# A graph layer's edge sort: three half-group row buffers, more tiles and node columns issued by SyncE

## What was changed

There are three buffers of half-groups in place of two. SP issues nine tiles, those of the batches in `ROW_BATCHES`, and nine columns of nodes; its program is a written list, `SP_PLAN`. VectorE multiplies the places of SP's tiles by the bytes of a row and puts them into `row_b`, so SP's DMAs take byte addresses from the register as they are. The node addresses are read back one column at a time into a ring of four. ScalarE (ACT) issues the loads of part 1's last two chunks. Batch 0 is turned and ranked within the count. The fetches of part 1 all stand ahead of mend 2, and VectorE's mend 2 ahead of its join. VectorE's loop over pairs of batches is unrolled. The last block of two columns becomes two of one, whose squares ScalarE sums as it makes them.

```diff
-ROW_HALVES = tuple(range(2, 15, 2))
+RING_H = 3
+REST_SLOT = N_HALVES % RING_H * HALF
+ROW_BATCHES = (5, 10, 15, 21, 26, 31, 36, 86, 92)
 ROW_T = BT - 1
 ROW_N = 32
 PIECES = P // ROW_N
-NODE_S = 4
+NODE_S = 9
+NODE_RING = 4
+ROW_RING = 4
 
...
-        ("join", 1, 0), ("mend", 2), ("join", 1, 1)]
...
+        ("mend", 2), ("join", 1, 0), ("join", 1, 1)]
...
              ("scatter", 8, 10), ("rest",), ("mend", 1), ("fetch", 0, NODE_S, NODE_S + 1), ("landed",), ("fetch", 0, NODE_S + 1, NODE_J),
-             ("fetch", 1, 0, EARLY_J), ("mend", 2), ("fetch", 1, EARLY_J, NODE_J), ("fetch", 2, 0, NODE_J)]
-
-BLOCKS = [4, 4, 4, 3, 3, 3, 2, 2]
+             ("fetch", 1, 0, NODE_J), ("mend", 2), ("fetch", 2, 0, NODE_J)]
+
+SP_PLAN = [('at', 0), ('get', 0), ('rows', 0, 0), ('rows', 0, 1), ('half', 3), ('rows', 0, 2), ('at', 1), ('rows', 0, 3),
+           ('get', 1), ('rows', 1, 0), ('rows', 1, 1), ('half', 4), ('at', 2), ('rows', 1, 2), ('get', 2), ('rows', 1, 3),
+           ('load', 0, 0), ('at', 3), ('rows', 2, 0), ('half', 5), ('get', 3), ('rows', 2, 1), ('rows', 2, 2),
+           ('rows', 2, 3), ('at', 4), ('rows', 3, 0), ('half', 6), ('get', 4), ('rows', 3, 1), ('rows', 3, 2),
+           ('rows', 3, 3), ('at', 5), ('half', 7), ('rows', 4, 0), ('get', 5), ('rows', 4, 1), ('node_at',), ('rows', 4, 2),
+           ('rows', 4, 3), ('half', 8), ('at', 6), ('rows', 5, 0), ('get', 6), ('rows', 5, 1), ('rows', 5, 2),
+           ('rows', 5, 3), ('half', 9), ('rows', 6, 0), ('rows', 6, 1), ('rows', 6, 2), ('rows', 6, 3), ('half', 10),
+           ('nodes', 0, 3), ('half', 11), ('nodes', 3, 7), ('half', 12), ('nodes', 7, 11), ('half', 13), ('nodes', 11, 15),
+           ('half', 14), ('nodes', 15, 19), ('half', 15), ('nodes', 19, 23), ('half', 16), ('nodes', 23, 27), ('half', 17),
+           ('at', 7), ('nodes', 27, 28), ('get', 7), ('nodes', 28, 29), ('load', 1, 0), ('load', 1, 1), ('rows', 7, 0),
+           ('half', 18), ('rows', 7, 1), ('rows', 7, 2), ('rows', 7, 3), ('at', 8), ('nodes', 29, 30), ('half', 19),
+           ('get', 8), ('nodes', 30, 31), ('rest',), ('rows', 8, 0), ('rows', 8, 1), ('rows', 8, 2), ('rows', 8, 3),
+           ('nodes', 31, 36), ('load', 2, 0), ('load', 2, 1)]
+
+BLOCKS = [4, 4, 4, 3, 3, 3, 2, 1, 1]
 blocks = [(sum(BLOCKS[:k]), sum(BLOCKS[:k + 1])) for k in range(len(BLOCKS))]
 NB = len(blocks)
 assert blocks[-1][1] == NODE_J
...
+        row_at = slot_i[0:1, 0:2 * P].bitcast(U32).rearrange("a (b p) -> a b p", p=P)
+        node_at = ramp_i[0:1, 0:NODE_RING * P].bitcast(U32).rearrange("a (b p) -> a b p", p=P)
...
+            def rows_moved(n):
+
+                moved = by_row(n, n % RING_H)
+                for k in range(PIECES if moved else 0):
+                    sp.wait_ge(row_out[n % RING_H][k], 16 * ROW_N * moved)
+
             def load_half(n):
 
-                g, h = n // 2, n % 2
-                if n >= 2:
-                    sp.wait_ge(scattered, (n - 1) * HALF)
-                if n - 2 in ROW_HALVES:
-                    for k in range(PIECES):
-                        sp.wait_ge(row_out[h][k], 16 * ROW_N * by_row(n - 2, h))
+                h, old = n % RING_H, n - RING_H
+                if old >= 0:
+                    sp.wait_ge(scattered, (old + 1) * HALF)
+                rows_moved(old)
                 w = HALF * BT * FE
                 sp.dma_start(rows[:, HALF * h:HALF * h + HALF, :, :].rearrange("p a b c -> p (a b c)"),
                              edge_main[:, n * w:n * w + w]).then_inc(rows_in[h], 16)
 
             load_half(0)
...
             def load_rest():
 
-                sp.wait_ge(scattered, N_BATCH - GB + 1)
-                sp.dma_start(rows[:, 0, 0:REST_T, :].rearrange("p a b -> p (a b)"),
+                sp.wait_ge(scattered, (N_HALVES - RING_H) * HALF + 1)
+                rows_moved(N_HALVES - RING_H)
+                sp.dma_start(rows[:, REST_SLOT, 0:REST_T, :].rearrange("p a b -> p (a b)"),
                              edges[P * MAIN:N_EDGES - TAIL, :].rearrange("(p t) f -> p (t f)", p=P)).then_inc(rest_in, 16)
-                sp.dma_start(rows[0:TAIL, 0, REST_T, :], edges[N_EDGES - TAIL:N_EDGES, :]).then_inc(rest_in, 16)
-
-            def store_places(n):
-
-                sp.wait_ge(place_ready, n * HALF + 1)
-                sp.dma_start(row_at_d[n % 2, :].rearrange("(p n) -> p n", n=1),
-                             place[:, n % 2 * HALF, ROW_T:ROW_T + 1]).then_inc(row_at_out, 16)
-
-            def load_places(n):
-
-                sp.wait_ge(row_at_out, 16 * by_row(n))
-                sp.dma_start(row_at[0:1, n % 2, :], row_at_d[n % 2:n % 2 + 1, :]).then_inc(row_at_in, 16)
-
-            def row_piece(n, k):
-
-                s = max(p for p in range(NP_) if FIRST[p] <= n * HALF)
-                flat = sorted_d[s].rearrange("(a n) f -> a (n f)", a=1)
+                sp.dma_start(rows[0:TAIL, REST_SLOT, REST_T, :], edges[N_EDGES - TAIL:N_EDGES, :]).then_inc(rest_in, 16)
+
+            def store_places(i):
+
+                sp.wait_ge(row_b_ready, i + 1)
+                sp.dma_start(row_at_d[i, :].rearrange("(p n) -> p n", n=1),
+                             row_b[:, i % ROW_RING:i % ROW_RING + 1]).then_inc(row_at_out, 16)
+
+            def load_places(i):
+
+                sp.wait_ge(row_at_out, 16 * (i + 1))
+                sp.dma_start(row_at[0:1, i % 2, :], row_at_d[i:i + 1, :]).then_inc(row_at_in, 16)
+
+            def row_piece(i, k):
+
+                b = ROW_BATCHES[i]
+                n = b // HALF
+                if k == 0:
+                    sp.wait_ge(row_at_in, 16 * (i + 1))
+                    sp.wait_ge(rows_in[n % RING_H], 16 * (n // RING_H + 1))
+                s = max(p for p in range(NP_) if FIRST[p] <= b)
+                flat = sorted_d[s].bitcast(U8).rearrange("(a n) f -> a (n f)", a=1)
                 _, at = nc.values_load_multi_w_load_instructions(
-                    row_at[0:1, n % 2, k * ROW_N:(k + 1) * ROW_N], engines=[mybir.EngineType.SP], min_val=0, max_val=P * M[s] - 1,
+                    row_at[0:1, i % 2, k * ROW_N:(k + 1) * ROW_N], engines=[mybir.EngineType.SP], min_val=0, max_val=(P * M[s] - 1) * 4 * FE,
                     skip_runtime_bounds_check_because="a place is a rank among the part's edges, below their number")
                 for r in range(ROW_N):
                     p = k * ROW_N + r
-                    sp.dma_start(flat[:, bass.ds(at[r] * FE, FE)], rows[p:p + 1, n % 2 * HALF, ROW_T, :]).then_inc(row_out[n % 2][k], 16)
+                    sp.dma_start(flat[:, bass.ds(at[r], 4 * FE)],
+                                 rows[p:p + 1, b % (RING_H * HALF), ROW_T, :].bitcast(U8)).then_inc(row_out[n % RING_H][k], 16)
 
             def node_places():
...
-                sp.dma_start(node_at[0:1, :, 0:NODE_P], node_at_d[:, 0:NODE_P].rearrange("(a j) p -> a j p", a=1)).then_inc(node_at_in, 16)
-                sp.wait_ge(node_at_in, 16)
-                sp.wait_ge(mend_out, 16)
-                sp.wait_ge(blank_out, 16 * NP_)
+                for j in range(NODE_RING):
+                    load_nodes(j)
+
+            def load_nodes(j):
+
+                sp.dma_start(node_at[0:1, j % NODE_RING, 0:NODE_P], node_at_d[j:j + 1, 0:NODE_P]).then_inc(node_at_in[j % NODE_RING], 16)
 
             def node_piece(i):
 
                 j, k = i // PIECES, i % PIECES
+                if i == 0:
+                    sp.wait_ge(mend_out, 16)
+                    sp.wait_ge(blank_out, 16 * NP_)
+                if k == 0:
+                    sp.wait_ge(node_at_in[j % NODE_RING], 16 * (j // NODE_RING + 1))
                 flat = scanned_d[0].bitcast(U8).rearrange("(a n) f -> a (n f)", a=1)
                 m = node_rows(k)
                 _, at = nc.values_load_multi_w_load_instructions(
-                    node_at[0:1, j, k * ROW_N:k * ROW_N + m], engines=[mybir.EngineType.SP], min_val=0, max_val=(P * M[0] + P) * 4 * FR,
+                    node_at[0:1, j % NODE_RING, k * ROW_N:k * ROW_N + m], engines=[mybir.EngineType.SP], min_val=0, max_val=(P * M[0] + P) * 4 * FR,
                     skip_runtime_bounds_check_because="a node's end is a row of the scanned part or of the block after it")
                 for r in range(m):
                     p = k * ROW_N + r
                     sp.dma_start(feat[p:p + 1, j, 0:FR].bitcast(U8), flat[:, bass.ds(at[r], 4 * FR)]).then_inc(node_in[k], 16)
+                if k == PIECES - 1 and j + NODE_RING < NODE_S:
+                    load_nodes(j + NODE_RING)
 
             sp.wait_ge(const_ready, 2)
             for k in range(NP_):
                 sp.dma_start(scanned_d[k][P * M[k]:P * M[k] + 1, :], blank[:, :]).then_inc(blank_out, 16)
-            AFTER = {2: [("load", 0, 0)],
-                     14: [("at",), ("nodes", 1)],
...
+            def load_chunk(s, c):
+                a, b = CHUNKS[s][c]
+                k = FIRST_CHUNK[s] + c
+                act.dma_start(xs[:, k % 2, 0:b - a, :].rearrange("p a b -> p (a b)"),
```

(112 more changed lines are left out.)

## What the kernel has to compute

```python
row = edge_index[0]
seg_sum = jax.ops.segment_sum(edge_attr, row, num_segments=N)
seg_max = jax.ops.segment_max(edge_attr, row, num_segments=N)
cnt = jax.ops.segment_sum(jnp.ones((edge_attr.shape[0], 1), edge_attr.dtype), row, num_segments=N)
seg_mean = seg_sum / jnp.maximum(cnt, 1.0)
seg_max = jnp.where(cnt > 0, seg_max, 0.0)
h = jnp.concatenate([seg_sum, seg_max, seg_mean, u[batch]], axis=1)
h = jax.nn.relu(h @ W1 + b1)
return h @ W2 + b2          # then layernorm(x + this)
```

## The kernel as it stood

| what | value |
|---|---|
| time, median of 3 runs | 1151.02 us (1149.79 to 1151.12) |
| the profiled execution: time, span | 1151.22 us, 1149.3 us |
| GpSimd (POOL) busy | 856.7 us, 75% |
| VectorE (DVE) busy | 751.3 us, 65% |
| TensorE (PE) busy | 592.6 us, 52% |
| ScalarE (ACT) busy | 346.8 us, 30% |
| scatters by GpSimd (L554) | 799, mean 970 ns |
| fetches by GpSimd (L599) | 71, mean 952 and 961 ns |
| DMAs by SP for edge rows, for nodes | 896, 500 |
| SP's load of part 2's two chunks (L426) | 1047.03 us from the start |

### One profiled run, no edit

The page is one execution under the profiler, slowest core; times in us unless marked ns, Lnnn a source line. Parts: engine busy times, 40 slices in busy tenths (PEclk is TensorE's granted clock), DMA queues, the critical chain, the costliest instruction groups (busy, mean ns, idle before and its releaser), DMA issues.

```text
span 1149.3 us, 23027 instructions
## 1 busy us (share of the span) xinstructions
PE 592.6 (52%) x5866; PEld 510.2 (44%) x5869; DVE 751.3 (65%) x1930; ACT 346.8 (30%) x1778; POOL 856.7 (75%) x896
## 2 busy tenths in 40 slices
PE   6889877373774444444467557444402323500046
PEld 6788767372674433334357247443402222400024
DVE  7999977778763444334497576444489998732924
ACT  6333345252453232333205135332211221300013
POOL 4777777777777777777777777777777777777774
PEclk9999999999999999999999965555555555555559
DMA  2010012013110101101010110101425645003421
GB/s 94 14 38 14 15 38 101 14 37 144 35 38 13 36 13 39 34 15 36 13 36 15 37 30 20 37 13 37 159 61 210 256 161 183 19 13 126 181 80 46
DMA packets 41453, 71.89 MB, mean 63 GB/s; under 512 B 21574, under 2 KB 35574, under 8 KB 39704
## 3 DMA queue, kind: packets, MB, share of 16 engines
q1 hardware_dynamic: 10568, 28.76, 7.6%
q0 software_dynamic: 27936, 15.57, 6.1%
q10 hardware_dynamic: 2864, 26.67, 5.8%
HBM read 30.33 MB, written 40.60 MB: 62 GB/s over the span
## 4 chain that ended last, share of the span: by engine, by line
POOL 45%; DVE 17%; issue 17%; PE 15%; ACT 3%; DMA 2%; DVEq 0%; POOLq 0%
POOL sorted L554 42%; DVE hot_c L949 4%; POOL got L599 2%; DVE rs L1216 2%; ACT hot_t L630 2%; PE match L788 2%; DVE rs L1218 2%; PE entry_p L798 2%; PE hot_tp L773 2%; PE match L789 2%; PE entry_p L799 2%; PE steps_p L767 2%; PE misc_p L879 1%; PE misc_p L754 1%; DVE hot_c L953 1%
## 5 line engine op out<-in xcount | busy, mean ns | idle before, releaser
L554 POOL DMA_INDIRECT sorted<-rows,place x799 | 775.4, 970 | 254.1 <-issue 240.4
L641 ACT ACTIVATE rank_of<-match 128x128 bf16<-128x128 f32 x806 | 209.7, 292 | 330.5 <-PE match L789 227.6
L798 PE MATMUL entry_p<-part,hot_t 95*128 95x33 bf16 x806 | 112.9, 243 | 249.3 <-DVE part L988 249.2
L788 PE MATMUL match<-hot_t 128*128 128x128 bf16 x806 | 178.9, 310 | 97.3 <-ACT hot_t L630 97.3
L798 PEld LDWEIGHTS entry_p<-part,hot_t 95*128 95x128 bf16 x806 | 97.8, 126 | 263.3 <-DVE part L988 263.2
L630 ACT COPY hot_t<-hot_tp 128x1024 bf16<-128x1024 bf16 (+1 forms) x101 | 102.0, 1010 | 324.8 <-PE hot_tp L773 323.6
L789 PE MATMUL match<-before,ident_b 128*128 128x128 bf16 x806 | 181.8, 314 | 0.0
L641 ACT ACTIVATION_READ_ACCUMULATOR rank_of<-match 128x1 f32 x806 | 180.3, 224 | 0.0
L788 PEld LDWEIGHTS match<-hot_t 128*128 128x128 bf16 x806 | 116.3, 146 | 119.5 <-issue 112.7
L1002 DVE TENSOR_TENSOR place<-base,rank 128x8 f32 (+2 forms) x101 | 17.0, 169 | 211.2 <-POOLq L565 156.0
L789 PEld LDWEIGHTS match<-before,ident_b 128*128 128x128 bf16 x806 | 118.5, 147 | 0.3 <-issue 0.3
(11 more groups left out here) (173 smaller groups left out, 857.7 us busy)
## 6 DMA issues: line engine op xcount, KB each, us to landing
scanned<-rs ACTq DMA_DIRECT2D x4, 4096.0 KB, 15.9
sorted<-rows SPq DMA_DIRECT2D x896, 0.1 KB
rows<-in_edge_attr SPq DMA_DIRECT2D x20, 640.0 KB
sorted<-rows,place POOLq DMA_INDIRECT x799
xs<-sorted SPq DMA_DIRECT2D x4, 2048.0 KB, 9.9
feat<-scanned SPq DMA_DIRECT2D x500, 0.2 KB
scanned<-rs ACTq DMA_DIRECT2D x1, 4288.0 KB, 12.9
scanned<-rs ACTq DMA_DIRECT2D x1, 3584.0 KB
```

The lines of the kernel that those rows point to most:

```text
L554: pool.indirect_dma_start(out=sorted_d[s], out_offset=bass.IndirectOffsetOnAxis(ap=place[0:n, slot, t:t + 1], axis=0), in_=rows[0:n, slot, ...
L641: ins = nc.scalar.activation(rank_of[:, par, t, :], match[h][:, (t % (BT // 2)) * P:(t % (BT // 2) + 1) * P], ACT.Relu, accum_out=rank[:, ...
L788: nc.tensor.matmul(o, hot_t[:, par, t, :], hot_t[:, par, t, :], start=True, stop=False)
L798: nc.tensor.matmul(o, hot_t[0:HI, par, t, :], part1[0:HI, par, :, t], start=True, stop=False)
```

## A guess before measuring

GpSimd's queue was taken to bound the kernel from first scattered tile to last fetch. Terms of -2.5, -1.3, -6.3, +4.5 and -1.0 summed to -6.6 us, for 1144.5 us, range 1139.5 to 1150.

## On the chip

New time over old: 1.0305, so slower.

The changed kernel takes 1185.38 us (median of 4 runs, 1180.91 to 1190.59) against 1150.57 us before in the same measurement: a ratio of 1.0305, 95% interval 1.0254 to 1.0356. It is slower by 3%, outside the predicted range. The profiled execution took 1188.57 us, its span is 1186.7 us.

A forecast was written before the change was run, and what follows sets the result against it.

The forecast's parts named there:

- where SP stands when part 1's load is due: In SP's list: part 1's first load put near 811 us, then 15 pieces until about 1040, part 2's load about 1041.
- The way to the other side: SP falls behind one microsecond a piece more late in the kernel; part 2's load 15 us late, about 1153 us.
- The slack: On the chain from part 2's load, due at about 1041 us, to mend 2: some 6 us to spare.
- GpSimd's queue: Bounds the kernel from first scattered tile to last fetch; the change takes seven DMAs off it, pitch 1.26 to 1.27 us.
- two tiles: Two more tiles of edges go to SP, bringing the last scatter and mend 1 forward by 2.5 us.
- the earlier first place: At the start, turning batch 0 ahead of the count's end brings the first place forward by an estimated 1.3 us.
- Five fetches that had stood behind mend 2: On GpSimd near the end: these five fetches are saved, 6.3 us; they had hidden the mended rows' round trip.
- the round trip of the mended rows: Gather, add and store stand open before part 2's first fetch, costing an estimated 4.5 us.
- the last two columns: At the kernel's end, blocks of one column give about 1 us.
- Unrolled places and more small DMAs: Rival in the experiments: these slow the work itself, time above 1175 us wherever loads are issued; no chance given.
- a TensorE clock of 0.6 on the mean: Same rival: lower granted clock from about 190 us on slows the work, time above 1175 us; no chance given.
- Part 1's late load: Rival in the experiments: it sets the end; above 1170 us if left late, below 1155 if alone moved; no chance given.

## Looking back

### Why the prediction was wrong

In what follows SP is SyncE; a piece is a run of up to 32 DMAs of one row each that SP issues one after the other, for edge rows or for node rows. A part is one of the three portions in which the edges are sorted; its load brings its sorted rows back to be scanned. A mend repairs the rows of a part that cross partitions: a gather by GpSimd, an add, a store. A fetch is one of GpSimd's indirect DMAs at the end, which bring the rows where nodes end. Times such as "at 859.1 us" count from the start of the execution.

**The main cause.** The changed kernel is slower because SP's list of small DMAs has no slack left, and the load of part 2's sorted rows stands at its end. The load goes out at 1091.4 us, some 41 us later than the scatters would allow (GpSimd starts mend 1, just behind the last scatter, at 1049.6, and where SP waits for the scatters this load follows mend 1 by 1.0 to 1.1), and scan, mend 2 and the last 25 fetches all follow it. With the loads of parts 1 and 2 issued by ScalarE, and nothing else moved, the kernel takes 1143.65 us in place of 1185.38.

**The step that failed: where SP stands when part 1's load is due.** The prediction put SP at that load "near 811 us" and counted from there: 15 pieces of 15.2 us each up to part 2's load. The pieces were sized well: from 859.9 to 1091.4 us they took 15.4 each, short waits included. But SP reached the load only at 859.1 us, 48 us later than forecast and 41 us later than the scatters allow it: where SP did wait for them it went out at 817.6 (before) and at 818.2 (with five columns for SP in place of nine). From 357 us on SP had had only 2.2 us of waits. The prediction gave no row for the 811, and nothing was summed for the 57 pieces ahead of the load. At 12.6 us a piece when quiet (10.3 of DMAs and 2.3 of loading addresses) they make 718 us; from the first piece at 81 us that is 799, 19 us before the load is due, with nothing else in the list counted. SP's timeline shows the first two pieces and the largest item of the rest, the node addresses stored (L500) and read back (L507); L493 issues edge rows:

```profile
81.03 23.20 SPq L493 DMA_DIRECT2D sorted<-rows  x64
...
340.16 6.75 SPq L500 DMA_DIRECT2D node_at_d<-node_b  x9
357.10 1.10 SPq L507 DMA_DIRECT2D ramp_i<-node_at_d  x4
360.45 23.16 SPq L493 DMA_DIRECT2D sorted<-rows  x64
```

The node addresses take 18 us (340.2 to 360.4, less 2.3 for the next piece's addresses). Ten pieces between 161.8 and 312.9 us, beside the load, scan and store of part 0, took 15.1 us each with what stands between them, 25 us more than ten quiet ones. The 17 us that are left go with some 35 single DMAs and short waits. In the kernel before SP waited 202 us for GpSimd; these waits had absorbed all delays, and the change spent them.

**The way to the other side** was named as it happened, SP falling behind, but only for a rate that is worse late: 15 us of delay and 1153 us. The delay was 41 to 48 us and was there when part 1's load was reached; the last pieces kept their rate. "Slower" got a chance of 0.09.

**The slack.** The prediction put part 2's load at 1041 us with some 6 us to spare before mend 2. Where the scatters allow it, it went out at 1044.3. From this load to mend 2 the work takes 49.4 to 49.5 us where GpSimd waits for it (1091.40 to 1140.80, and 1046.68 to 1096.22 with both loads on ScalarE), while GpSimd's queue needs 52.9 from mend 1 to mend 2 (1045.95 to 1098.81 before, with the same 41 fetches between). With the load 1.0 us behind mend 1, that leaves about 2.4 us to spare, not 6.

**GpSimd's queue.** That seven DMAs fewer make the queue shorter was right as far as the queue sets the end. With the loads by ScalarE mend 1 came 3.1 us earlier, where 3.8 had been forecast: 2.5 for two tiles and 1.3 for the earlier first place. The first scatter started 0.8 us earlier (24.67 in place of 25.47), which leaves 2.3 for the tiles. In the changed kernel mend 1 came 3.6 us later: GpSimd waited 10.1 us for places beyond its first wait, where it had waited 2.4. The late scans of part 1 held up these places; with part 1's first two loads alone issued by ScalarE these waits were 1.8 us and mend 1 came at 1043.4, 2.5 us earlier than before the change.

**The end of the kernel.** Five fetches that had stood behind mend 2 are gone (6.3 us), and the round trip of the mended rows lies open instead. It was put at 4.5 us, with no row behind it; from mend 2's start to the next fetch it measured 4.5 (1140.80 to 1145.31), but 1.25 of that had been there before, when a fetch followed at once, so the cost is 3.3. From mend 2 to the end the kernel takes 45.9 us in place of 50.5. Of the 4.6 us saved, 2.8 lie between mend 2 and the last fetch, and 1.8 behind the last fetch (12.4 to 10.6 us), where the last two columns are now taken one by one and 1.0 had been forecast; that share was not run alone.

**The sum.** Without the lost load the forecast of 1144.5 us is met within a microsecond by the 1143.65 us measured with ScalarE's loads, partly by luck. In its profiled run, against the one before: -3.1 us up to mend 1 (forecast -3.8), +0.5 from there to mend 2 (forecast 0), -2.9 from mend 2 to the last fetch (forecast -1.8), -2.1 behind it (forecast -1.0). The errors go both ways. The error of 41 us in the changed kernel is one term that the sum did not have.

**Rivals.** Unrolled places and more small DMAs are all still there in the kernel with ScalarE's loads, and so is a TensorE clock of 0.6 on the mean, and it is the fastest. Part 1's late load is not the main cause: with only that load moved the kernel takes 1179.2 us, with only part 2's moved 1148.49. Nor does it need ScalarE's queue: with five columns for SP in place of nine and all loads left with it, it takes 1148.8.

The Trainium skill, in "DMA: Bandwidth & Descriptors", section "Anatomy of one DMA — SWDGE (gpsimd) path", says that a wait for a semaphore happens on the issuing sequencer before dispatch, not in the DMA engines. By that rule a load takes its turn among all that its sequencer still has to issue. The section is on GpSimd's DMAs; the traces here agree for SP's and ScalarE's: part 2's load was issued 0.5 us after the last of 154 node DMAs (1090.9 to 1091.4), at 1046.7 from the other sequencer, and with five columns at 1044.3, after SP had waited 55.3 us for the scatters.

### What to carry to other kernels

Before work is moved to an engine that looks idle, add up its whole list from its first item to the one transfer that others wait for, and compare with the time at which that transfer is due; the rate of the last stretch alone says nothing of where it starts. Where an engine issues its list in order, as SP did in every trace here, a transfer on the critical path should not stand behind work that can be late: give it to another queue, or leave the list the slack that its waits showed before the change.

A list without slack also has nothing that absorbs its own variation. Up to part 1's load four kernels have the same list with nine columns, and its last DMA of a half-group ahead of that load was issued at 833.0, 823.4, 838.1 and 832.4 us; most of the spread is there by 360 us. The times of the changed kernel run from 1180.91 to 1190.59 us and, with part 2's loads alone moved, from 1144.45 to 1158.88; with both loads moved they run from 1143.49 to 1143.72. That the one spread makes the other is an argument: there is one trace of each kernel.

### What was not expected of the hardware

**Loading addresses.** SP's trace has an instruction of its own for the addresses of each piece; this is the view of that source line for the 36 pieces of nodes, durations min, median, max in ns:

```profile
L519 SPq TENSOR_LOAD <-ramp_i x36: 2058/2123/7929, 490.5 to 1079.4; - x36
```

The 36 pieces of edge rows have the same median, 2.12 us. 2.1 us for each of 72 pieces are some 150 us of SP. With addresses in bytes, the DMAs of a piece of edge rows take 10.2 to 10.7 us undisturbed, like those of nodes, where they took about 14.4 before, when SP multiplied each place by the row's size; no run changes that alone. In stretches with large transfers they take 12 to 16 (16.5 us at 161.8; 44.26 us with pauses for three pieces after 875.7).

**TensorE's clock.** In the profiled run of the changed kernel the granted clock is full (2.4 GHz) up to 190 us, 0.70 of it from 190 to 200 and 0.50, the 1.2 GHz level, from 210 to 240; in the profile's page it stays between 0.5 and 0.7 to the end. TensorE was busy for 7.9 of the 10 us before it fell. In that of the kernel before it is full up to 660 us, with 8.3 busy us in the last 20, and 0.50 from 680 on. No time here follows it. Another run of the changed kernel had 0.999 on the mean and was the slowest of its four, 1190.59 us; the kernel before took 1151.22 at 0.803 and 1149.87 to 1154.41 at 0.59 to 0.66; the one with five columns took 1148.12 at 0.997 and 1147.85 at 0.608; the one with ScalarE's loads took 1143.49 at 0.596.
